# Two encoders and an attention on eight cores: the order of the weight tiles around the second encoder layers, and the layout of the first pieces

## The edit

- The stream's order becomes: ER1, ten tiles of EI1, all of ER2, the last six tiles of EI1, real queries, real keys, all of EI2, real values, imaginary queries, imaginary keys, imaginary values, and the rest as before.
- The norm of the imaginary encoder falls under the real queries, its transposes stand between real queries and real keys, and its gelu and splits run beside the real keys and the first tiles of EI2.
- The copies of the real queries out of PSUM move from ScalarE to VectorE.
- The first two blocks of real values are computed right after EI2, around the transposes of the imaginary states; five blocks instead of six stand behind the last scores.
- The input x and the four pieces of the first tile lie in DRAM so that each 256 KB transfer reads one contiguous stretch. Sizes and counts of the transfers are the same.

```diff
-EI2_BEFORE_Q = 6
+EI1_BEFORE_ER2 = 10
+ENC_ORDER = (ER1, ER2, EI1, EI2)
...
-STREAM = ([(m, k) for m in (ER1, EI1, ER2) for k in range(KT)]
-          + [(EI2, k) for k in range(EI2_BEFORE_Q)] + [("q", 0)] + [(EI2, k) for k in range(EI2_BEFORE_Q, KT)]
-          + [("k", 0), ("q", 1), ("k", 1), ("v", 0), ("v", 1), ("o", 0), ("o", 1)]
+STREAM = ([(ER1, k) for k in range(KT)] + [(EI1, k) for k in range(EI1_BEFORE_ER2)] + [(ER2, k) for k in range(KT)]
+          + [(EI1, k) for k in range(EI1_BEFORE_ER2, KT)] + [("q", 0), ("k", 0)] + [(EI2, k) for k in range(KT)]
+          + [("v", 0), ("q", 1), ("k", 1), ("v", 1), ("o", 0), ("o", 1)]
...
-                    sp.dma_start(x_raw[:, 4 * i:4 * i + 4, :], io["xT"][:, 4 * i:4 * i + 4, :]).then_inc(x_in[i], 16)
+                    sp.dma_start(x_raw[:, 4 * i:4 * i + 4, :],
+                                 io["xT"][i].rearrange("p (k b) -> p k b", k=4)).then_inc(x_in[i], 16)
...
-                                 io["w_stream"][0, :, j * BANK:(j + 1) * BANK]).then_inc((first_in + [raw_in[0]])[j], 16)
+                                 io["w_stream"][0, j * QUAD:(j + 1) * QUAD, :].rearrange(
+                                     "r (q c) -> (r q) c", q=4)).then_inc((first_in + [raw_in[0]])[j], 16)
... ScalarE
+                split(*range(s1 + 3, at("k", 0) + 1))
+                deviation(1)
+                normalise(1)
+                s2 = at(EI2, 0)
+                split(s2)
+                gelu(1, *range(KT))
+                split_h(1, 0)
+                keep_key(0, 0)
+                split(s2 + 1)
+                split_h(1, 1)
+                keep_key(0, 2)
+                split(s2 + 2)
+                split_h(1, 2)
+                split(s2 + 3)
+                split_h(1, 3)
+                split(*range(s2 + 4, at("k", 1) + 1))
                 copy_states(1)
+                split_states(1)
+                keep_values(0, 1)
... VectorE
+                split(*range(s1 + 3, at("k", 0) + 1))
+                statistics(1, range(4, 8), (enc_done, ENC_ORDER.index(EI1) + 1))
+                keep_query(0, 0)
+                invert(1)
+                keep_query(0, 1)
+                keep_query(0, 2)
+                s2 = at(EI2, 0)
+                split(s2)
+                keep_query(0, 3)
+                split_h(1, 0)
+                keep_key(1)
+                split(s2 + 1)
+                split_h(1, 1)
+                keep_key(3)
+                split(s2 + 2)
+                split_h(1, 2)
+                split(s2 + 3)
+                split_h(1, 3)
+                split(*range(s2 + 4, at("k", 1) + 1))
+                split_states(1)
... TensorE
-                encode(EI1, range(4, KT))
-                encode(ER2, range(4))
-                turn_normed(1)
-                encode(ER2, range(4, KT))
-                encode(EI2, range(2))
+                encode(EI1, range(4, EI1_BEFORE_ER2))
+                encode(ER2, range(KT))
+                encode(EI1, range(EI1_BEFORE_ER2, EI1_BEFORE_ER2 + 2))
                 turn_states(0)
-                encode(EI2, range(2, EI2_BEFORE_Q))
+                encode(EI1, range(EI1_BEFORE_ER2 + 2, KT))
                 for mt in range(DK):
                     project("q", 0, mt, Q_BANK[0][mt], q_done)
-                encode(EI2, range(EI2_BEFORE_Q, KT))
+                turn_normed(1)
                 for mt in range(DK):
                     pe.wait_ge(q_free, mt + 1)
                     project("k", 0, mt, K_BANK[0][mt], k_done)
-                    if mt == 1:
-                        turn_states(1)
+                encode(EI2, range(KT))
+                values(0)
+                turn_states(1)
+                values(1)
...
-                values(0, 1)
+                values(2)
                 scores(3)
-                values(2, 3, 4, 5, 6, 7)
+                values(3, 4, 5, 6, 7)
```

More of the change, by code:

```diff
@@ L288, in _ @@
                     sp.wait_ge(ready, t + 1)
+                    into = head_w[which][:, :]
                     if which in HEAD_TILES:
                         source = io["w_stream"][SPLIT + HEAD_TILES.index(which)]
-                    else:
-                        source = io["w_top2"] if which[0] == "top2" else io["xT"].rearrange("p k b -> p (k b)")
-                    sp.dma_start(head_w[which][:, :], source).then_inc(head_in[which], 16)
+                    elif which[0] == "top2":
+                        source = io["w_top2"]
+                    else:
+                        into, source = into.rearrange("p (i f) -> p i f", i=4), io["xT"].rearrange("i p f -> p i f")
+                    sp.dma_start(into, source).then_inc(head_in[which], 16)
                 sp.wait_ge(y_done, 1)
@@ L376, in copy_states @@
                 def copy_states(e):
-                    act.wait_ge(enc_done, 3 + e)
+                    act.wait_ge(enc_done, ENC_ORDER.index((ER2, EI2)[e]) + 1)
                     act.activation(out_raw[:, :].rearrange("p (j b) -> p j b", j=4), ps[:, 4 * e:4 * e + 4, :],
@@ L399, in keep_key @@
                     last.then_inc(k_free_act, 1)
[L401 to L406, removed]
                 def square(mt):
@@ L488, in _ @@
                 split(*range(5, s0 + 3))
[L489 to L503, removed]
+                split(s0 + 3)
+                deviation(0)
+                normalise(0)
+                split(s0 + 4, s0 + 5)
+                for i in range(4):
+                    gelu(0, *range(4 * i, 4 * i + 4))
+                    split(s0 + 6 + i)
+                for i in range(4):
+                    split_h(0, i)
+                    split(s0 + 10 + i)
+                s1 = at(ER2, KT - 1) + 1
+                split(*range(s0 + 14, s1 + 2))
                 copy_states(0)
-                split(s0 + 2)
+                split(s1 + 2)
                 split_states(0)
[L507 to L511, removed]
+                split(*range(s1 + 3, at("k", 0) + 1))
[14 more added lines that the diff above has]
+                split(*range(s2 + 4, at("k", 1) + 1))
                 copy_states(1)
+                split_states(1)
+                keep_values(0, 1)
                 act.wait_ge(neg_bias_set, 1)
[L515 to L518, removed]
+                split(at("v", 1))
                 for mt in range(DK):
@@ L523, in _ @@
                 split(at("o", 0))
-                keep_values(0, 1)
+                keep_values(2)
                 square(3)
                 split(at("o", 1))
-                keep_values(2)
+                keep_values(3)
                 act.wait_ge(shifted, 1)
                 act.activation(prob[:, :, :, :], prob[:, :, :, :], ACT.Sqrt).then_inc(root_done, 1)
-                keep_values(3)
+                keep_values(4)
                 act.wait_ge(shifted, 2)
                 act.activation(prob[:, :, :, :], prob[:, :, :, :], ACT.Exp, scale=HD ** -0.5).then_inc(exp_done, 1)
-                keep_values(4)
+                keep_values(5)
                 split(at("int", 0))
-                keep_values(5, 6, 7)
+                keep_values(6, 7)
                 for kt in range(DK):
@@ L643, in split_states, with keep_query @@
                                           tokens(s_hi[e][:, kt, :].bitcast(F32)), ALU.subtract).then_inc(s_lo_done, 1)
-                def keep_query(mt):
-                    dve.wait_ge(q_done, DK + mt + 1)
+                def keep_query(e, mt):
+                    dve.wait_ge(q_done, DK * e + mt + 1)
                     for i in range(2):
-                        last = dve.tensor_scalar(q[HD:P, mt, i, :], ps[head_rows(i), Q_BANK[1][mt], :],
-                                                 qk_bias[head_rows(i), 1, mt:mt + 1], None, ALU.add)
+                        last = dve.tensor_scalar(q[head_rows(e), mt, i, :], ps[head_rows(i), Q_BANK[e][mt], :],
+                                                 qk_bias[head_rows(i), e, mt:mt + 1], None, ALU.add)
                     last.then_inc(q_free, 1)
@@ L778, in _ @@
                                   ALU.add).then_inc(mask_set, 1)
[L779 to L790, removed]
-                split(s0 + 2)
-                split_states(0)
-                split(*range(s0 + 3, at("k", 1) + 1))
-                keep_key(1)
+                s0 = at(ER1, KT - 1) + 1
+                split(*range(5, s0 + 2))
+                statistics(0, range(4), (enc_done, 1))
+                split(s0 + 2)
+                invert(0)
+                split(*range(s0 + 3, s0 + 10))
+                for i in range(4):
+                    split_h(0, i)
+                    split(s0 + 10 + i)
+                s1 = at(ER2, KT - 1) + 1
+                split(*range(s0 + 14, s1 + 3))
+                split_states(0)
+                split(*range(s1 + 3, at("k", 0) + 1))
[8 more added lines that the diff above has]
+                split_h(1, 0)
+                keep_key(1)
+                split(s2 + 1)
[6 more added lines that the diff above has]
```

(37 more changed lines are left out.)

## What the kernel has to compute

```python
def enc(W1, b1, g, be, W2, b2):
    h = gelu(_ln(x @ W1.T + b1, g, be))              # x: 1024 x 2048, W1: 2048 x 2048
    return (h @ W2.T + b2).reshape(Bsz, N, D)        # W2: 2048 x 2048, N = 4, D = 512
sr = enc(er_W1, er_b1, er_g1, er_be1, er_W2, er_b2)  # real encoder
si = enc(ei_W1, ei_b1, ei_g1, ei_be1, ei_W2, ei_b2)  # imaginary encoder
qr = heads(sr @ Wq_r.T + bq_r)
qi = heads(si @ Wq_i.T + bq_i)
kr = heads(sr @ Wk_r.T + bk_r)
ki = heads(si @ Wk_i.T + bk_i)
vr = heads(sr @ Wv_r.T + bv_r)
vi = heads(si @ Wv_i.T + bv_i)
...                                                  # ar, ai from qr, qi, kr, ki
w = softmax(sqrt(ar ** 2 + ai ** 2 + 1e-08) * HD ** (-0.5))
...                                                  # mixing, output projection, interference, head
```

## Where the time went without the edit

| | before |
|---|---|
| time, median of 3 runs | 417.8 us (417.62 to 460.12) |
| time of the profiled execution | 417.71 us |
| its span, slowest core | 415.8 us (cores: 410.6 to 415.8) |
| TensorE busy | 389.6 us (94%) |
| VectorE, ScalarE busy | 289.9 us, 269.5 us |
| moved by DMA | 95.50 MB, mean 230 GB/s |
| chain that ended last | PE 45%, DMA 18%, ACT 17%, DVE 16% |
| granted TensorE clock | 0.992 to 1.0 on all cores |

### Its profile

How to read it: one execution, slowest core, us unless ns; L and a number is a source line. 1 busy time by engine, 2 the same in 40 slices (tenths; PEclk the granted TensorE clock), 3 DMA queues, 4 the chain that set the end, 5 groups by cost and what they waited for, 6 DMA issues and landing times.

```text
span 415.8 us, 5286 instructions; the slowest of 8 cores (410.6 to 415.8 us)
## 1 busy us (share of the span) xinstructions
PE 389.6 (94%) x2217; PEld 320.0 (77%) x2217; DVE 289.9 (70%) x280; ACT 269.5 (65%) x294; POOL 17.0 (4%) x21
## 2 busy tenths in 40 slices
PE   0859899899999999999999999999999999999997
PEld 0538667686787777877887887888878899999987
DVE  1549677868987689797566885377698468889330
ACT  3546465899858996788756884665685685433123
POOL 3001700000000000000000000030000000000000
PEclk9998999999999999999999999999999999999999
DMA  7999999999999999998599820412302559792000
GB/s 213 273 333 337 323 327 349 342 339 329 341 340 345 333 339 334 348 348 293 166 292 344 313 102 2 143 63 101 102 2 101 177 173 299 263 280 75 0 2 0
DMA packets 14281, 95.50 MB, mean 230 GB/s; under 512 B 1767, under 2 KB 1800, under 8 KB 2984
## 3 DMA queue, kind: packets, MB, share of 16 engines
q1 hardware_dynamic: 13970, 94.90, 69.0%
q0 software_dynamic: 288, 0.27, 0.4%
HBM read 95.08 MB, written 0.08 MB: 229 GB/s over the span
## 4 chain that ended last, share of the span: by engine, by line
PE 45%; DMA 18%; ACT 17%; DVE 16%; issue 2%; SPq 2%; DVEq 0%; ACTq 0%
DMA raw<-w_stream 18%; ACT w_hi L343 9%; PE ps L965 6%; DVE w_lo L604 5%; PE ps L960 5%; PE ps L962 5%; PE ps L924 5%; PE ps L925 4%; PE ps L926 4%; ACT h L368 3%; PE ps L918 2%; PE ps L919 2%; PE ps L920 2%; DVE dot L727 2%; PE ps L1141 2%
## 5 line engine op out<-in xcount | busy, mean ns | idle before, releaser
L604 DVE TENSOR_TENSOR w_lo<-raw,w_hi 128x2048 fp32r<-128x2048 f32 x79 | 180.0, 2290 | 62.3 <-ACT w_hi L343 62.2
L343 ACT ACTIVATE w_hi<-raw 128x2048 fp32r<-128x2048 f32 x79 | 151.7, 1927 | 61.5 <-DMA raw<-w_stream 61.2
L960 PE MATMUL ps<-w_hi,x_hi 128*128 128x512 f32 x124 | 35.0, 405 | 6.4 <-ACT w_hi L343 6.4
L965 PE MATMUL ps<-w_lo,x_hi 128*128 128x512 f32 x124 | 35.3, 406 | 4.1 <-DVE w_lo L604 3.9
L965 PE MATMUL ps<-w_lo,h_hi 128*128 128x512 f32 x128 | 35.4, 398 | 1.6 <-DVE w_lo L604 1.6
L960 PE MATMUL ps<-w_hi,h_hi 128*128 128x512 f32 x128 | 34.7, 393 | 0.0
L962 PE MATMUL ps<-w_hi,h_lo 128*128 128x512 f32 x128 | 34.3, 390 | 0.0
L962 PE MATMUL ps<-w_hi,x_lo 128*128 128x512 f32 x124 | 34.2, 398 | 0.0
L960 PEld LDWEIGHTS ps<-w_hi,x_hi 128*128 128x128 f32 x124 | 22.9, 191 | 14.0 <-ACT w_hi L343 7.1
L965 PEld LDWEIGHTS ps<-w_lo,x_hi 128*128 128x128 f32 x124 | 22.0, 189 | 14.6 <-DVE w_lo L604 10.7
L965 PEld LDWEIGHTS ps<-w_lo,h_hi 128*128 128x128 f32 x128 | 23.2, 188 | 9.5 <-DVE w_lo L604 5.2
(11 more groups left out here) (171 smaller groups left out, 626.0 us busy)
## 6 DMA issues: line engine op xcount, KB each, us to landing
raw<-w_stream SPq DMA_DIRECT2D x79, 1024.0 KB, 11.0
head_top_x<-w_stream SPq DMA_DIRECT2D x4, 1024.0 KB, 10.6
head_meas<-w_stream SPq DMA_DIRECT2D x2, 1024.0 KB, 8.9
x_raw<-xT SPq DMA_DIRECT2D x4, 256.0 KB, 12.2
raw<-w_stream SPq DMA_DIRECT2D x4, 256.0 KB, 7.5
head_x<-xT SPq DMA_DIRECT2D x1, 1024.0 KB, 6.6
head_post<-w_stream SPq DMA_DIRECT2D x1, 1024.0 KB, 10.6
head_top_z<-w_stream SPq DMA_DIRECT2D x1, 1024.0 KB, 13.0
```

The costliest lines, as they stand in the source:

```text
L343: act.activation(w_hi[:, s % RING, :], raw[:, s % RING, :], ACT.Identity).then_inc(hi_done, 1)
L604: dve.tensor_tensor(w_lo[:, s % RING, :], raw[:, s % RING, :], w_hi[:, s % RING, :].bitcast(F32), ALU.subtract).then_inc(lo_done, 1)
L960: pe.matmul(ps[:, base + j, :], hi[:, k, :], wh[:, j * BANK:(j + 1) * BANK], start=k == 0, stop=False)
L965: last = pe.matmul(ps[:, base + j, :], hi[:, k, :], wl[:, j * BANK:(j + 1) * BANK], start=False, stop=False)
```

## Expected

The weight stream was to bound the kernel until the first query projection, near 189 us, then TensorE. Sum: 417.8 - 2.1 + 1.9 + 1.4 - 1.9 = about 417; predicted 416.9 us, range 413.5 to 419.5.

## Timing with the edit

Change in run time: +0.67%.

The changed kernel takes 420.9 us (median of 6 runs) against 417.9 us: the ratio is 1.0067, with a 95% interval of 1.0045 to 1.0089. It is slower by 0.7%, about 2.8 us. One execution of each kernel (460.1 and 443.4 us) was in a slower state of the chip with a lower clock, and the ratio leaves it out: it compares 420.5 with 417.8 us.

A forecast was written before the change was run, and what follows sets the result against it.

The forecast's parts named there:

- lost cover at the softmax: At the softmax: five value blocks as cover instead of six, each 2.9 us, were expected to suffice.
- The ring at EI2's end: From the query projections on: the ring is full and TensorE sets the pace, 2.72 us a tile against 3.07 us.
- Six tiles earlier: First query projection starts six tiles earlier, so those six run at TensorE's pace: 2.1 us gained.
- The layout: At the start: contiguous first pieces win back 1.5 to 2 us, 1.9 in the sum; it may be nothing.
- The transposes of the imaginary norm: 16 transposes, before hidden in the transfers' slack, now stand in the stretch TensorE sets: 1.9 us lost.
- The crowded splits: At EI2's start: norm, key copies and splits crowd ScalarE and VectorE, third tile's low part late: 1.4 us lost.
- The way to the other side: Late imaginary norm, late EI2 start and uncovered softmax: together 9 us or more, 427 us; slower by over 2%: 0.03.

## Review

### Why the prediction was wrong

The prediction was 416.9 us, a gain of 0.9 us; the kernel lost 2.8 us. (Its own sum, 417.8 - 2.1 + 1.9 + 1.4 - 1.9, comes to 417.1.) The terms that it had came out near their sizes; one wait was missing from the sum, that of the transposes of the imaginary states for ScalarE's copy. It stood there at nothing, without a reason.

- **The main cause.** TensorE waits 2 to 3 us on every core for ScalarE's copy of the imaginary states, and on the cores that end last it then runs for about 3 us at a granted clock of 0.50. With that copy put ahead of the split of the imaginary key tile, together with the split of the states and the copy of the first value block, the kernel took 418.8 us where the unedited changed kernel took 421.6 us on the same chip. On that chip the kernel before took 419.2 us, so the edit gives back the whole loss, within the intervals (ratios to the kernel before: 0.9991 and 1.0060).
- **Why the wait arose.** The copy was as late before: it ended 5.8 us after the last product of EI2, because ScalarE's fixed order puts the split of the imaginary key tile ahead of it, and that tile had just landed. Before, two blocks of real keys (5.6 us) stood between EI2 and the transposes; now one block of real values (3.2 us) does. The prediction had no term for this. It looked for lost cover at the softmax, five value blocks instead of six, and expected those to suffice; they did: no core waits between 248 us and the mixing. The lateness was to be read in the trace of the kernel before, in the copy's start at 232.43 us against the end of EI2 at 228.48 us. It was hidden on six cores, and on the other two 0.30 and 0.43 us of it stood in the list of waits; the slowest core's list did not show it.
- **The ring at EI2's end.** The prediction said that from the projections on the ring is full and TensorE sets the pace. That is not so up to the end of EI2. Before, between 220 and 230 us, TensorE was busy for 9.38 of 10 us, the transfers ran at 345 GB/s, and ScalarE waited for each tile; this is why the key tile's split, and the copy behind it, came late. After, with two projections in a row, the ring was full at EI2's start (transfers busy for 0.30 of the time between 180 and 190 us). But from the ninth EI2 tile on every split waited for its transfer, the splits started 3.1 us apart, and TensorE took 2.72 us for a tile. The split was 6.2 us ahead of TensorE at the ninth tile and 2.7 us at the sixteenth. The key tile's split began at 240.76 us, 2.1 us after EI2's last product had ended, as in the kernel before (2.0 us).
- **The clock.** Behind the wait of 2.0 to 3.0 us TensorE ran at the lower level, 0.50, on three cores of one trace and four of another; without the wait none of the cores did there. From the first query projection to the mixing these four needed 127.1 to 128.3 us, the four that only waited 124.6 to 126.4 us, and the cores of the kernel with the copy ahead 122.5 to 123.8 us. So a core that is hit loses some 2 us more than the wait. The time is that of the slowest core, so it is enough that some are hit. How much of the 2.8 us is wait and how much is clock was not measured apart.
- **Six tiles earlier, a gain of 2.1 us:** right, as far as the traces show; at a clock near 1.0 it was not run alone. The first query projection starts 20.7 us earlier; six tiles of the stream are 6 x 3.07 = 18.4 us, and they came back behind it at 6 x 2.72 = 16.3 us.
- **The layout, a gain of 1.9 us:** right in kind and about in size. The rest of the 20.7 us is 2.3 us, and the median core moved 272 GB/s instead of 232 in the first 20 us, worth 2.4 us at 342 GB/s. That the strided reads would be a third of the slow start was a guess with no row behind it, so the size is luck. Alone in the kernel before, on a chip with a mean clock of 0.92, it gave a ratio of 0.9932 (0.9915 to 0.9950), 3.0 us. At a clock near 1.0 it was not run alone.
- **The transposes of the imaginary norm, a loss of 1.9 us:** 16 of them stand at 179.20 us in the trace and take 1.91 us, as foreseen.
- **The crowded splits, a loss of 1.4 us:** the waits came as foreseen, 0.50 and 0.96 us at the third EI2 tile on core 0, 1.7 us over the first tiles on the median core. Their removal is worth less, about 0.6 us: with the later key copies moved behind four more splits (on top of the copy edit) these waits were gone, 0.5 us came back at the last EI2 tiles, and the kernel took 418.2 us instead of 418.8 us, with intervals that overlap.
- **The way to the other side, 427 us:** it did not come. The transposes of the imaginary norm follow the real queries without a wait, and EI2 starts straight behind the real keys, at 191.84 us on core 0.
- **The count.** Between the projection and the mixing 16.3 us (six more tiles) + 1.9 us (transposes) + 1.7 us (crowded splits) + 2.3 us (the wait for the copy), the waits as medians of the cores, are 22.2 of the 23.1 us that were added; the rest was not taken apart. With the copy ahead the change is about even (0.9991), and with the later key copies too it is 0.25% faster than before.
- **It depends on the clock.** On the chip with a mean granted clock near 0.92 two kernels kept the copy in its late place, and no core waited for it: over EI2 the clock was 0.81, TensorE took 3.15 us for a tile, and the stream, at 3.07 us, kept up. The changed order with the old layout was 0.3% faster than before there (ratio 0.9967), with the new layout and later key copies 1% (0.9902). The unedited changed kernel was not run at that clock.

### What to carry to other kernels

When a change reorders TensorE's work, list each hand-over to another engine that it touches, and compare, in the trace of the kernel before, when the other engine is done with how much TensorE work is left between; a hand-over that is late but hidden shows in no list of waits, or only on some cores. In an engine with a fixed order of work, what others wait for goes ahead of the split of a tile that is needed only later. And where the slowest core sets the time, expect that a wait of TensorE of 2 to 3 us can cost a core more than its length: here some 2 us more on 7 of 16 cores.

### What was not expected of the hardware

- A wait of 2.0 to 3.0 us was followed by a granted clock of 0.50 on some cores and not on others, and the length does not tell them apart: in one trace the clock of core 5 fell after 2.01 us, that of core 2 did not after 2.83 us.
- Two chips ran the kernel before at 434.6 us and 419.2 us, with a mean granted clock of about 0.92 and 1.0. The changed order was slower than before near 1.0 (ratio 1.0060, new layout) and a little faster near 0.92 (0.9967, even with the old layout).
- On the slower chip the stretches at 0.81 were alike in pairs of cores (0 and 1, 2 and 3, 4 and 5, 6 and 7) and not in whole dies: in one trace cores 0 and 1 were at 0.81 for 45.0 us from 37 us on, cores 2 and 3 for 11.7 us.
- Reading the first 2 MB (x in four transfers, the first tile in four) from contiguous stretches instead of rows of 2 KB at a pitch of 8 KB took some 2 to 3 us off the start, at the same size of transfer; the median core went from 232 to 272 GB/s in the first 20 us, and near a clock of 0.92 from 231 to 268 GB/s.
